# Separate queue entries for the B and the C rows, and new per-engine orders, in a ViT, Mamba and mixture-of-experts kernel

## The edit

The kind `load` (B of a quarter and then C of it) becomes two kinds, `states` (B) and `reads` (C), so that the queue's list can place them apart; each waits for `bc_stored` itself, where `load` did so once in four. The lists of VectorE, ScalarE, TensorE and the sync queue are replaced. The operations, their sizes, the buffers (4 for B, 2 for C) and GpSimd's list are the same. (Some entries only move from the end of a list to its start with a lag one higher, as `norm 1 1` of VectorE; that is the same place.) In the queue's list `patch` moves from ahead of `share 0` to behind `share 1`. In the diff below the lists are cut.

```diff
--- before.py
+++ after.py
@@ -59,70 +59,71 @@
 
 ORDER = {
     "dve": [
-        (3, 'b', 'output', 3), (1, 'f', 'wo', 0), (3, 'b', 'dt', 1), (1, 'f', 'norm', 0, 1), (3, 'b', 'input', 4), (2, 'f', 'sig', 1), (3, 'b', 'half', 3),
-        (2, 'f', 'up', 1), (1, 'f', 'sig', 0), (3, 'b', 'scan', 4), (2, 'f', 'down', 1), (1, 'f', 'up', 0), (3, 'b', 'input', 5), (2, 'f', 'norm', 1, 2),
-        (1, 'f', 'down', 0), (3, 'b', 'ys', 0), (3, 'b', 'output', 4), (3, 'b', 'scan', 5), (3, 'b', 'half', 4), (1, 'f', 'norm', 1, 0), (3, 'b', 'output', 5),
...
-        (1, 'f', 'score', 1, 0, 1), (3, 'b', 'scan', 6), (3, 'b', 'output', 6), (1, 'f', 'score', 1, 1, 1), (1, 'f', 'score', 1, 1, 0), (0, 'f', 'score', 0, 0, 1),
-        (0, 'f', 'score', 0, 0, 0), (2, 'b', 'dt', 0), (3, 'b', 'half', 6), (1, 'f', 'score', 1, 2, 0), (0, 'f', 'score', 0, 1, 1), (3, 'b', 'input', 7),
-        (1, 'f', 'score', 1, 3, 0), (3, 'b', 'output', 7), (0, 'f', 'score', 0, 3, 1), (3, 'b', 'half', 7), (0, 'f', 'score', 0, 3, 0), (2, 'b', 'input', 0),
-        (1, 'f', 'score', 1, 4, 1), (1, 'f', 'score', 1, 4, 0), (2, 'b', 'scan', 0), (2, 'b', 'input', 1), (0, 'f', 'score', 0, 4, 1), (1, 'f', 'score', 1, 5, 1),
...
-        (1, 'f', 'den', 1), (2, 'b', 'half', 2), (2, 'b', 'gate', 1), (1, 'f', 'wo', 1), (2, 'b', 'scan', 3), (0, 'f', 'den', 0), (1, 'f', 'norm', 1, 1),
+        (2, 'f', 'norm', 1, 1), (3, 'b', 'output', 3), (1, 'f', 'wo', 0), (3, 'b', 'dt', 1), (3, 'b', 'half', 3), (1, 'f', 'norm', 0, 1), (2, 'f', 'sig', 1),
+        (3, 'b', 'input', 4), (2, 'f', 'up', 1), (1, 'f', 'sig', 0), (3, 'b', 'scan', 4), (2, 'f', 'down', 1), (1, 'f', 'up', 0), (3, 'b', 'input', 5),
+        (2, 'f', 'norm', 1, 2), (1, 'f', 'down', 0), (3, 'b', 'output', 4), (3, 'b', 'ys', 0), (3, 'b', 'scan', 5), (3, 'b', 'half', 4), (1, 'f', 'norm', 1, 0),
+        (3, 'b', 'output', 5), (0, 'f', 'conv', 0), (3, 'b', 'half', 5), (2, 'b', 'gate', 0), (3, 'b', 'input', 6), (1, 'f', 'score', 1, 0, 0), (0, 'f', 'norm', 0, 0),
...
+        (1, 'f', 'score', 1, 0, 1), (3, 'b', 'scan', 6), (3, 'b', 'input', 7), (0, 'f', 'score', 0, 0, 1), (1, 'f', 'score', 1, 1, 0), (0, 'f', 'score', 0, 0, 0),
+        (1, 'f', 'score', 1, 1, 1), (3, 'b', 'output', 6), (2, 'b', 'dt', 0), (0, 'f', 'score', 0, 1, 1), (3, 'b', 'half', 6), (1, 'f', 'score', 1, 2, 0),
...
+        (1, 'f', 'score', 1, 5, 0), (0, 'f', 'score', 0, 4, 0), (0, 'f', 'score', 0, 4, 1), (1, 'f', 'score', 1, 5, 1), (2, 'b', 'input', 2), (3, 'b', 'merge'),
+        (1, 'f', 'score', 1, 6, 0), (1, 'f', 'score', 1, 6, 1), (3, 'b', 'route'), (0, 'f', 'score', 0, 5, 0), (0, 'f', 'score', 0, 5, 1), (2, 'b', 'half', 0),
+        (2, 'b', 'scan', 1), (0, 'f', 'score', 0, 6, 0), (1, 'f', 'score', 1, 7, 1), (1, 'f', 'score', 1, 7, 0), (0, 'f', 'score', 0, 6, 1), (2, 'b', 'scan', 2),
+        (1, 'f', 'den', 1), (2, 'b', 'half', 2), (2, 'b', 'gate', 1), (1, 'f', 'wo', 1), (2, 'b', 'scan', 3), (0, 'f', 'den', 0),
     ],
     "act": [
-        (2, 'f', 'norm', 1, 1), (3, 'b', 'dt', 1), (1, 'f', 'square', 0, 1), (2, 'f', 'gate', 1), (1, 'f', 'norm', 0, 1), (2, 'f', 'sig', 1), (1, 'f', 'gate', 0),
-        (3, 'b', 'decay', 4, 0), (1, 'f', 'sig', 0), (3, 'b', 'decay', 4, 1), (3, 'b', 'decay', 4, 2), (3, 'b', 'decay', 4, 3), (3, 'b', 'decay', 5, 0),
...
-        (2, 'b', 'project', 1, 1), (0, 'f', 'turn', 0, 7, 1), (2, 'b', 'sigmoid', 1), (1, 'f', 'den', 1), (2, 'b', 'gate', 1), (0, 'f', 'value', 0, 1),
-        (2, 'b', 'decay', 3, 3), (1, 'f', 'square', 1, 1), (0, 'f', 'den', 0), (2, 'b', 'xproj', 1),
+        (3, 'b', 'xproj', 1), (2, 'f', 'norm', 1, 1), (3, 'b', 'dt', 1), (1, 'f', 'square', 0, 1), (2, 'f', 'gate', 1), (1, 'f', 'norm', 0, 1), (2, 'f', 'sig', 1),
+        (3, 'b', 'decay', 4, 0), (1, 'f', 'gate', 0), (1, 'f', 'sig', 0), (3, 'b', 'decay', 4, 1), (3, 'b', 'decay', 4, 2), (3, 'b', 'decay', 4, 3),
...
+        (0, 'f', 'value', 0, 0), (2, 'b', 'project', 1, 1), (2, 'b', 'sigmoid', 1), (0, 'f', 'score', 0, 7, 0), (0, 'f', 'score', 0, 7, 1), (1, 'f', 'value', 1, 1),
+        (0, 'f', 'turn', 0, 7, 0), (0, 'f', 'turn', 0, 7, 1), (2, 'b', 'decay', 3, 1), (1, 'f', 'den', 1), (2, 'b', 'gate', 1), (0, 'f', 'value', 0, 1),
+        (2, 'b', 'decay', 3, 2), (2, 'b', 'decay', 3, 3), (1, 'f', 'square', 1, 1), (0, 'f', 'den', 0),
     ],
     "pe": [
...
-        (0, 'f', 'score', 0, 0, 0), (3, 'b', 'sum', 4), (1, 'f', 'turn', 1, 1, 0), (0, 'f', 'turn', 0, 0, 1), (1, 'f', 'turn', 1, 1, 1), (1, 'f', 'score', 1, 2, 0),
-        (0, 'f', 'turn', 0, 0, 0), (0, 'f', 'score', 0, 1, 1), (3, 'b', 'sum', 5), (0, 'f', 'score', 0, 1, 0), (1, 'f', 'score', 1, 2, 1), (3, 'b', 'leave'),
-        (3, 'b', 'sum', 6), (0, 'f', 'turn', 0, 1, 1), (0, 'f', 'turn', 0, 1, 0), (1, 'f', 'turn', 1, 2, 0), (1, 'f', 'turn', 1, 2, 1), (0, 'f', 'score', 0, 2, 1),
...
-        (0, 'f', 'score', 0, 6, 1), (1, 'f', 'score', 1, 7, 1), (1, 'f', 'score', 1, 7, 0), (0, 'f', 'turn', 0, 6, 0), (2, 'b', 'sum', 0), (1, 'f', 'turn', 1, 7, 1),
-        (0, 'f', 'turn', 0, 6, 1), (1, 'f', 'turn', 1, 7, 0), (0, 'f', 'score', 0, 7, 0), (0, 'f', 'score', 0, 7, 1), (1, 'f', 'value', 1, 1), (0, 'f', 'turn', 0, 7, 0),
-        (2, 'b', 'project', 1, 1), (0, 'f', 'turn', 0, 7, 1), (1, 'f', 'den', 1), (0, 'f', 'value', 0, 1), (1, 'f', 'wo', 1), (0, 'f', 'den', 0), (2, 'b', 'xproj', 1),
-        (1, 'f', 'norm', 1, 1), (2, 'b', 'sum', 1), (2, 'b', 'dtproj', 1), (0, 'f', 'wo', 0), (1, 'f', 'gate', 1), (0, 'f', 'norm', 0, 1), (2, 'b', 'sum', 2),
+        (1, 'f', 'turn', 1, 0, 0), (2, 'b', 'dtproj', 0), (1, 'f', 'turn', 1, 0, 1), (1, 'f', 'score', 1, 1, 0), (0, 'f', 'score', 0, 0, 1), (0, 'f', 'score', 0, 0, 0),
+        (1, 'f', 'score', 1, 1, 1), (3, 'b', 'sum', 4), (0, 'f', 'turn', 0, 0, 1), (3, 'b', 'sum', 5), (1, 'f', 'turn', 1, 1, 0), (0, 'f', 'turn', 0, 0, 0),
+        (0, 'f', 'score', 0, 1, 1), (1, 'f', 'turn', 1, 1, 1), (1, 'f', 'score', 1, 2, 0), (0, 'f', 'score', 0, 1, 0), (1, 'f', 'score', 1, 2, 1), (3, 'b', 'sum', 6),
...
+        (1, 'f', 'turn', 1, 6, 1), (0, 'f', 'turn', 0, 5, 1), (1, 'f', 'turn', 1, 6, 0), (0, 'f', 'score', 0, 6, 0), (1, 'f', 'score', 1, 7, 1),
+        (1, 'f', 'score', 1, 7, 0), (0, 'f', 'score', 0, 6, 1), (2, 'b', 'project', 1, 1), (0, 'f', 'turn', 0, 6, 0), (1, 'f', 'turn', 1, 7, 1),
+        (1, 'f', 'turn', 1, 7, 0), (0, 'f', 'turn', 0, 6, 1), (0, 'f', 'score', 0, 7, 0), (0, 'f', 'score', 0, 7, 1), (1, 'f', 'value', 1, 1), (0, 'f', 'turn', 0, 7, 0),
+        (0, 'f', 'turn', 0, 7, 1), (1, 'f', 'den', 1), (0, 'f', 'value', 0, 1), (1, 'f', 'wo', 1), (0, 'f', 'den', 0), (2, 'b', 'xproj', 1), (1, 'f', 'norm', 1, 1),
+        (2, 'b', 'sum', 0), (2, 'b', 'dtproj', 1), (0, 'f', 'wo', 0), (1, 'f', 'gate', 1), (0, 'f', 'norm', 0, 1), (2, 'b', 'sum', 1), (2, 'b', 'sum', 2),
     ],
     "sp": [
-        (3, 'b', 'load', 7), (2, 'b', 'patch'), (2, 'b', 'share', 0), (2, 'b', 'load', 0), (2, 'b', 'load', 1), (2, 'b', 'load', 2), (2, 'b', 'load', 3),
-        (2, 'b', 'share', 1), (3, 'b', 'store'), (2, 'b', 'load', 4), (0, 'f', 'conv', 0), (2, 'b', 'load', 5), (2, 'b', 'load', 6),
+        (3, 'b', 'reads', 6), (2, 'b', 'share', 0), (3, 'b', 'reads', 7), (2, 'b', 'states', 0), (2, 'b', 'reads', 0), (0, 'f', 'conv', 0), (2, 'b', 'states', 1),
+        (2, 'b', 'states', 2), (2, 'b', 'reads', 1), (2, 'b', 'reads', 2), (2, 'b', 'states', 3), (2, 'b', 'reads', 3), (2, 'b', 'share', 1), (2, 'b', 'patch'),
+        (3, 'b', 'store'), (2, 'b', 'states', 4), (2, 'b', 'states', 5), (2, 'b', 'reads', 4), (2, 'b', 'states', 6), (2, 'b', 'reads', 5), (2, 'b', 'states', 7),
     ],
     "pool": [
         (2, 'b', 'keep'), (3, 'b', 'route'),
@@ -438,25 +439,29 @@
                 q.wait_ge(dtbc_ready, i * 2 + d + 1)
                 q.dma_start(bc_d[d], dtbc[DTR:DTR + 2 * NS, d, :]).then_inc(bc_stored, 16)
 
-            def load(i, g):
+            def load_b(i, g):
                 if is_first(i) and g == HBUF - 1:
                     q.wait_ge(rows_zeroed, 16)
                 d, n = divmod(g, HALF)
-                if n == 0:
-                    q.wait_ge(bc_stored, i * 32 + d * 16 + 16)
-                    q.sem_inc(q_waited, 1)
+                q.wait_ge(bc_stored, i * 32 + d * 16 + 16)
+                q.sem_inc(q_waited, 1)
                 if g >= HBUF:
                     q.wait_ge(acc_done, i * QUARTERS + g - HBUF + 1)
                 elif not is_first(i):
                     q.wait_ge(acc_done, (i - 1) * QUARTERS + max(range(g, QUARTERS, HBUF)) + 1)
                 q.dma_start(hs[:, g % HBUF, :, :], bc_d[d:d + 1, n * QN:(n + 1) * QN, :].to_broadcast([128, QN, SW])).then_inc(b_loaded[g % HBUF], 16)
+
+            def load_c(i, g):
+                d, n = divmod(g, HALF)
+                q.wait_ge(bc_stored, i * 32 + d * 16 + 16)
+                q.sem_inc(q_waited, 1)
                 if g >= CBUF:
                     q.wait_ge(out_done, i * QUARTERS + g - CBUF + 1)
                 elif not is_first(i):
```

(2 more changed lines are left out.)

## The program it belongs to

```python
# tower, twice, 197 tokens of 128 channels in 8 heads
x = x + softmax((h @ wq.T) @ (h @ wk.T).T * scale) @ (h @ wv.T) @ wo.T     # h = rmsnorm(x)
x = x + (silu(h2 @ wg.T) * (h2 @ wu.T)) @ wd.T                            # h2 = rmsnorm(x)

# Mamba, forward and on the reversed sequence, 16 states for each of 128 channels
dbc = xs @ W_xproj
dt_in, Bm, Cm = (dbc[..., :R], dbc[..., R:R + N], dbc[..., R + N:])
dt = jax.nn.softplus(dt_in @ W_dt + b_dt)
dA = jnp.exp(dt[..., None] * A)
dBx = dt[..., None] * Bm[:, :, None, :] * xs[..., None]
_, h = jax.lax.associative_scan(comb, (dA, dBx), axis=1)
y = jnp.einsum('blds,bls->bld', h, Cm) + D * xs

# experts: 8 of 64 for a token, at most 256 tokens to an expert, in order of the tokens
h = _layernorm(h + mamba(h))
h = _layernorm(h + moe(h))
```

## Baseline

| | before |
|---|---|
| median of 3 runs | 7483.51 us |
| the profiled execution: its own time, its span | 7491.75 us, 7489.9 us |
| VectorE busy | 6636.6 us (89%) |
| TensorE busy (matmul) | 6585.2 us (88%) |
| ScalarE busy | 6174.7 us (82%) |
| DMA, mean rate | 138 GB/s |
| VectorE busy between 500 and 1500 us | 892.95 of 1000 us |
| scans between 2500 and 5500 us | 230, so a round (8 of them) takes 3000 / 230 x 8 = 104.3 us |
| VectorE waits for B rows (L871), whole span | 63.4 us |

### Profiler output for the unedited kernel

How to read it: one execution, slowest core, us unless ns; L and a number is a source line. 1 busy time by engine, 2 the same in 40 slices (tenths; PEclk the granted TensorE clock), 3 DMA queues, 4 the chain that set the end, 5 groups by cost and what they waited for, 6 DMA issues and landing times. The chain is left out here.

```text
span 7489.9 us, 112318 instructions
## 1 busy us (share of the span) xinstructions
PE 6585.2 (88%) x33290; PEld 3740.9 (50%) x33290; DVE 6636.6 (89%) x8221; ACT 6174.7 (82%) x13680; POOL 870.9 (12%) x555
## 2 busy tenths in 40 slices
PE   6888888899999999999999999999999999998571
PEld 3444444455555555555555555555555555554240
DVE  2788989899999999999999999999999999999844
ACT  5777777788888889888898888988898888888435
POOL 0053635320000000000000000000000000000075
PEclk8998999999999999999999999999999999999775
DMA  3343433343334333333334333343333333343367
GB/s 107 114 145 130 148 114 128 109 148 135 137 133 153 140 135 139 136 148 144 132 135 147 148 135 137 138 147 142 139 139 131 146 141 132 133 152 131 134 124 226
DMA packets 282207, 1035.92 MB, mean 138 GB/s; under 512 B 37570, under 2 KB 129526, under 8 KB 273824
## 3 DMA queue, kind: packets, MB, share of 16 engines
q1 hardware_dynamic: 248352, 1014.00, 37.0%
q0 software_dynamic: 33792, 21.18, 1.8%
HBM read 955.77 MB, written 90.98 MB: 140 GB/s over the span
## 5 line engine op out<-in xcount | busy, mean ns | idle before, releaser
L880 DVE TENSOR_TENSOR_SCAN hs<-dA,hs 128x1584 f32<-128x1584 f32 x512 | 1766.4, 3450 | 3.1 <-ACT dA L690 2.9
L613 ACT ACTIVATE P<-psS,least_s 99x197 f32<-99x197 f32 x4096 | 1495.9, 475 | 153.4 <-DVE least_s L819 153.4
L1114 PE MATMUL psS<-KM,Q 128*99 128x394 f32 x4096 | 1559.6, 504 | 8.4 <-ACT PTs L621 4.2
L690 ACT ACTIVATE dA<-dt_,aneg 128x394 f32<-128x394 f32 x2048 | 1238.9, 642 | 212.2 <-DVE hs L880 192.6
L819 DVE TENSOR_REDUCE least_s<-psS 99x2 f32<-99x394 f32 x2048 | 1083.9, 561 | 120.2 <-PE psS L1114 99.2
L1121 PEld LDWEIGHTS psS<-cst,P 99*99 99x99 f32 x8192 | 849.9, 166 | 464.9 <-ACT P L613 396.0
L1121 PE MATMUL psS<-cst,P 99*99 99x99 f32 x8192 | 988.6, 257 | 67.9 <-ACT P L613 56.8
L621 ACT ACTIVATE PTs<-psS 99x396 f32<-99x396 f32 x2048 | 983.6, 552 | 40.5 <-PE psS L1121 31.5
L871 DVE TENSOR_TENSOR hs<-hs,u 128x1584 f32<-128x1584 f32 x512 | 922.0, 1801 | 63.4 <-DMA hs<-bc_scratch 63.4
L885 DVE TENSOR_TENSOR hs<-hs,cr 128x1584 f32<-128x1584 f32 x512 | 922.7, 1802 | 10.0
L1114 PEld LDWEIGHTS psS<-KM,Q 128*99 128x99 f32 x4096 | 600.0, 165 | 522.4 <-issue 324.3
(11 more groups left out here) (221 smaller groups left out, 9288.4 us busy)
## 6 DMA issues: line engine op xcount, KB each, us to landing
hs<-bc_scratch SPq DMA_DIRECT2D x512, 792.0 KB, 5.9
cr<-bc_scratch SPq DMA_DIRECT2D x512, 792.0 KB, 4.3
pat<-patches SPq DMA_DIRECT2D x64, 1176.0 KB, 6.8
more_scratch<-zeros SPq DMA_DIRECT2D x64, 197.0 KB, 3.2
rows_scratch<-hs SPq DMA_DIRECT2D x1, 12352.0 KB, 43.0
PTs<-more_scratch SPq DMA_DIRECT2D x24, 512.0 KB, 7.1
sum_scratch<-HW SPq DMA_DIRECT2D x64, 148.5 KB
hs<-rows_scratch SPq DMA_DIRECT2D x24, 386.0 KB, 3.4
```

Of the source, the lines that this page charges most:

```text
L613: last = nc.scalar.activation(P[:, r, b, m, 0:T], psS[0:CT, 2 * r + b, m * T:(m + 1) * T], ACT.Exp, bias=least_s[:, r, b, m:m + 1], scale= ...
L690: last = nc.scalar.activation(shifted(dA[:, g % 2, k, :]), images(dt_[:, d, :]), ACT.Exp, scale=aneg[:, d, n:n + 1])
L880: nc.vector.tensor_tensor_scan(h, a, h, 0.0, ALU.mult, ALU.add).then_inc(scan_ready, 1)
L1114: mm(psS[0:CT, 2 * r + b, 0:2 * T].rearrange("p (e t) -> p e t", e=2), Q[:, r, b, q * CT:(q + 1) * CT], KM[:, r, h % 2 * 2:h % 2 * 2 + 2, ...
```

## A guess before measuring

VectorE, busy 949 of 1000 us, was taken to bound about 64 rounds of about 104 us. No work goes; 0.8 us a round at the edge, partly lost to the patch, leaves 0.4, 28 us: 7455 us, between 7395 and 7530.

## On the chip

The edit hardly moved the run time (-0.26%).

The changed kernel takes 7468.81 us (median of 15 runs, 7459.98 to 7475.48) against 7488.03 us for the kernel before (15 runs, 7470.64 to 7503.02). The ratio is 0.9974 with a 95% interval of 0.9966 to 0.9982: 0.26% faster. The profiled execution after took 7473.77 us, span 7471.9 us; the two profiled spans differ by 18.0 us.

What follows compares the result with a forecast made beforehand.

Steps and rivals of the forecast that it cites:

- the term it counted on: At the round's edge, VectorE's new order gains 0.8 us a round, about 0.4 kept after the patch's delay, 28 us in all.
- The edge order: Half sum and sigmoid product ahead of quarter 4's input start the up product near 4043.7 instead of 4044.52, 0.8 us a round.
- The patch transfer: In the queue ahead of quarter 4's B load, it costs that load 2 to 3 us, so it lands near 4042.
- The routing rounds: In the ten or so rounds that route, the new places could give or take several us each; counted as 0.
- The split of B and C: In the queue, B can pass a C whose buffer is not free; alone it gives nothing in the steady part.
- The strongest way to end slower: Patch delays B of quarter 4 to near 4046: 2 us a round, +130 us, about 7610 us; milder form 7530.

## Afterwards

### Why the prediction was right in its time and wrong in its mechanism

**The outcome and its main cause.** The prediction said 7455 us, 28 us under 7483; the kernel measured 7468.81 against 7488.03, 19 us or 0.26% under. The main cause of that gain is not the one predicted, and that the forecast came out near is luck: the term it counted on came to almost nothing, and one that it did not have took its place. Before, TensorE's granted clock fell to half (1.2 GHz) for about 3.4 us in 30 of 48 steady rounds, mostly at the output projection of the second block behind 1.6 us of idle time. After the change it fell in none, which is worth 105.02 - 104.06 = 0.96 us a round. Apart from the clock the change made the steady rounds longer: those without a fall took 104.06 us before and take 104.63 us after. One unneeded matmul put into that idle time of the kernel before, with nothing else changed, took away all the falls at this place, left 11 rounds with a fall at another, and made the kernel 0.5% faster (ratio 0.9948). Executions of the kernel before differ in the same way: of eight, the shortest, 7472.07 us, had a mean granted clock of 0.955, and the longest, 7507.76 us, one of 0.951. The new lists, not the queue, took the falls away: with the new lists and the old queue there were none, with the old lists and the new queue there was one in each of the 48 rounds. The changed lists still have idle time at that projection, 1.35 us, and 0.58 us instead of 1.87 (medians) ahead of the up projection, where 5 of the 30 falls had been, and no falls.

Words used below: B is a set of rows that a DMA copies to all partitions, in eight quarters for each step of the Mamba layer. The round's edge is where VectorE multiplies B of quarter 4, the first of the backward direction (the input), multiplies the second block's gate by its sigmoid (the sigmoid product) and then by its up projection (the up product), and adds the halves of quarter 3 (the half sum). The step-size product is the multiplication that makes the other operand of the input; it ends just ahead of them. The patch transfer brings 1176 KB of images for a later step; the backward share is the write of the backward B and C rows to device memory, which stands ahead of the load of B for quarter 4.

The sum of the steady round, from runs with one part of the change each:

| part | us a round | from |
|---|---|---|
| no falls of the clock | -0.96 | before, all rounds 105.02 against those without a fall 104.06 |
| VectorE's new order at the round's edge | -0.74 | that order alone in the kernel before, 104.06 to 103.32 |
| the new lists elsewhere | +0.40 | 103.32 to 103.72, the changed kernel with the patch transfer moved back |
| the patch transfer behind the backward share | +0.91 | 103.72 to 104.63 |
| sum | -0.39 | measured 105.02 to 104.63 |

The parts are differences of means of one profiled execution each; where two act together, their shares depend on the order in which they are taken. One such pair is known: VectorE's new order at the edge alone, in the kernel before, also took the rounds with a fall from 30 to 16, as TensorE's idle time ahead of the up projection went from 1.87 us to under 1 us; with that its mean round went from 105.02 to 103.87 us. The table counts this share as falls.

**The edge order: right, by itself.** The prediction reckoned that with the half sum and the sigmoid product ahead of the input of quarter 4, VectorE would reach the up product 0.8 us earlier, bounded by ScalarE's exponential. With that order alone in the kernel before, rounds without a fall were 0.74 us shorter and the kernel took 7430.93 us, ratio 0.992. The wait that bounds it is there as reckoned, 1.5 us for the exponential.

**The patch transfer: right in kind, mis-sized, and this is the step that failed.** The prediction let the patch cost the load of B for quarter 4 2 to 3 us and let half of the 0.8 us survive. The flight from issue to landing did grow by 2.3 us (6.5 to 8.7), but the load was also issued 0.9 us later against the step-size product (3.55 us ahead of its end, 4.43 before), as the patch's own issue stands in front of it. Together that is 3.2 us, and VectorE waits 0.89 us for the load. These are figures of one round each. Over 48 rounds the load's flight went from 6.4 to 8.5 us (medians), and from the end of the step-size product to the up product it was 6.97 us before and is 6.83 us after (means), where the new order without the patch in the way has 5.97 us: hardly anything survived. With the patch transfer moved back the load lands after 6.5 us again, the wait is gone and the changed kernel takes 7410.89 us instead of 7468.81. The forecast of 0.4 us a round (which over 64 rounds is 26 us, not 28) should have been near none; the 0.39 us that was measured is made of other terms. The Trainium skill (DMA: Bandwidth & Descriptors, Queues, rings and completion order) says that the descriptors of one queue are consumed in ring order on each DMA engine, so what a load has to move stands behind what was issued ahead of it; the trace agrees, with the 197 KB of zeros behind the patches landing after 6.8 us instead of 3.2, and 8.7 us for this load.

**The clock: missed.** The prediction saw rounds of about 104 us and VectorE's idle time, and named no wait of VectorE for the output projection. The waits list of the kernel before had it: 12.5 us in 12 times out of 29 rounds, up to 1.3 us. A wait that comes in 12 rounds of 29, in a loop whose rounds are all alike, asks for a cause that is not in the lists. The Trainium skill (TensorE: Matmul & The Clock Gate, Part 1) describes a gate that lets half of the clock pulses through or all of them, by how busy the engine has recently been; the trace agrees on the two levels, 0.50 and 1.00, and each of the 30 falls follows an idle time of TensorE of 1.6 us or more.

**The routing rounds: a zero that was not one.** The first ten rounds also send tokens to the experts. The prediction counted nothing for them. The ten became 0.97 us longer, 9.7 us in all, though the new lists with the patch transfer moved back make them 1.1 us shorter (122.59 against 123.69). Here too the patch is what was lost, 2.07 us a round.

**The split of B and C: right.** The prediction gave it no worth in the steady part. The new lists with the old queue, B and C in one entry, have rounds of 103.76 us, those with the new queue but the patch moved back 103.72 us. So the split and the rest of the queue's new order come to nothing together; neither was timed alone.

**The new order elsewhere** was not looked at. It costs 0.40 us a round. Between the kernel with the new edge order alone (rounds without a fall) and the changed one with the patch transfer moved back, VectorE waits 0.35 us longer in the merge and 0.68 us longer at the score reductions, and saves 0.28 us ahead of a half sum, 0.17 us in the merge's statistics and 0.16 us ahead of a scan. In all it is idle for 4.24 and 4.69 us a round, 0.45 us more.

**The strongest way to end slower** was that the patch delays the load by more, to 7530 or 7610 us. It had the right cause, and its sum was too small: an input that starts at 4046 puts the up product near 4047.7, 3.2 us after 4044.52 and not 2, which over 64 rounds gives about 7690 us. With the new queue and the old lists, which want that load 3 us earlier, the kernel took 7766.86 us, as the clock fell in every round too. The new lists hid all but 0.89 us of it.

What stays open: what in the new lists took the falls away, the shorter idle times or something else, and why idle time of 1.35 us ahead of the projection brought no falls, 1.61 us brought 25 and 2.23 us (division of the heads one place later) brought 9 of 48. The same 1.61 us brought 16 with the new edge order alone, and none at that place with the old lists and the new queue. Also, the profiled spans differ outside these rounds: after the change the first scan of quarter 4 comes 7 us earlier, and from the last one to the end it takes 5.4 us longer; neither was examined.

### What to carry to other kernels

In a loop whose rounds do the same work, take the rounds' lengths apart before reckoning with their mean: two sizes point to something that is not in the schedule, here a half clock behind short idle times of TensorE, and a matmul that nobody needs can then pay for itself. A large transfer that nobody awaits must not be queued right ahead of a load that an engine is about to need; look for the load with the least slack and keep the queue empty in front of it. When a change replaces a whole schedule, time its parts alone: here the engines' lists alone gave 1.1%, and one place in the queue's list gave most of it back.

### What the runs showed of the hardware that was not expected

- A TensorE idle time of 1.6 us, in rounds where the engine is busy over 93% of the time, can be followed by 3.4 us at a granted clock of 0.50; with 4.55 to 5.97 us idle the half clock lasted 6.8 us, in all of 48 rounds.
- One idle time does not always do the same: 1.61 us ahead of the output projection stood in all 48 rounds of the kernel before, and the clock fell there in 25 of them.
- More TensorE work, 0.93 us a round, made rounds shorter on average, 105.02 to 104.34 us.
- A half clock of 3.4 us lengthened the round by 1.5 us on average (105.60 against 104.06); 25 of the 30 falls came at a projection that VectorE waits for, which in one of them took 2.97 us instead of 1.59.
